# Delta-rule attention in 64-row tiles of four heads, step rows put together on TensorE, beta from 16 columns, fewer matmuls of zeros, another order of operations

### What does this kernel compute?

```python
q, k = l2n(x @ Wq) * dh**-0.5, l2n(x @ Wk)            # 16 heads of 16
v, beta = silu(x @ Wv), sigmoid(x @ Wb)               # beta: one number per token and head
S_t = S_{t-1} + k_t (beta_t * (v_t - S_{t-1}^T k_t))^T ;  o_t = S_t^T q_t      # scan over 256 tokens
x = layernorm(x + (rmsnorm(o) * o_norm_weight) @ Wo)
u = silu(causal_conv4(ctx @ in_proj.T)); dt, B, C = split(u @ x_proj.T)        # state-space layer
state_t = state_{t-1} * exp(delta_t * A) + delta_t * u_t * B_t                 # 256 channels x 16 states
x = layernorm(x + (sum_n state_t * C_t + D * u) * silu(x))
x = layernorm(x + moe(x))      # 2 shared and 16 routed experts of width 176, the best 4 weighted
```

### What was edited?

- P, U, W, G and Q use 64-row tiles of four heads, with the blocks off the diagonal set to zero: half as many matmuls. K is spread over four blocks by one ScalarE and three GpSimd operations, the solution by two of ScalarE and two of VectorE, W by four small ones of ScalarE.
- The steps' rows: TensorE writes E, P, G and Q for both parities into one bank, and ScalarE copies them through two masks. "times" and VectorE's "top" are gone.
- beta: 16 columns x @ Wb, tanh on ScalarE, spread to heads by a matmul, 0.5 t + 0.5 on VectorE; before, 256 columns and a sigmoid.
- Loads are split and all issued from one queue, K and Wb first; the identity comes late.
- du has an operation of its own on GpSimd; decays wait for delta alone.
- Matmuls of zeros: 113 in eight places before, 70 in eight places after. The scheduler gets other durations and a table of offsets (LATER).

```diff
-FILL = {("k", 0): 9, ("P0", 0): 8, ("dt", 0): 8, ("UW0", 0): 38, ("wo1", 0): 9, ("yT", 0): 26, ("x3T", 0): 12, ("score", 0): 3}
+FILL = {("b", 0): 9, ("dt", 0): 3, ("UW0", 0): 34, ("sum", 6): 3, ("sum", 7): 3, ("yT", 0): 4, ("x3T", 0): 11, ("score", 0): 3}
...
-            k = min(open_, key=lambda k: (ways[k][0], -way[k] - AHEAD[stage(k[1])]))
+            k = min(open_, key=lambda k: (ways[k][0] + LATER.get(k, 0.0), -way[k]))
...
             sp.dma_start(xk[:, :, :], xk_d.rearrange("(k p) n -> p k n", p=P)).then_inc(s_xk, 16)
-            sp.dma_start(const[:, :], const_d).then_inc(s_const, 16)
-            sp.dma_start(qvb[:, :, :], qvb_d.rearrange("(k p) n -> p k n", p=P)).then_inc(s_qvb, 16)
+            sp.dma_start(wq[:, :, :], wq_d.rearrange("(k p) n -> p k n", p=P)).then_inc(s_wq, 16)
+            sp.dma_start(const[:, 0:C_ALL - P], const_d[:, 0:C_ALL - P]).then_inc(s_const, 16)
+            sp.dma_start(cx[:, :], ctx_d).then_inc(s_ctx, 16)
...
+            def tile_k_rest():
+                pool.wait_ge(s_k, 1)
+                for g in range(1, 2 * HT):
+                    pool.tensor_scalar(tile_k[:, :, g, :], ekq[:, :, C:2 * C], head_swap[:, g:g + 1], None, ALU.mult).then_inc(s_tile_kp, 1)
...
                 if name[0] == "P":
...
-                        mm = products(o, slice(W3 * j, W3 * j + W3), tile_k[:, m, :, :], ekq[:, m, :], 1)
+                        for r in (slice(0, 2 * TP), slice(2 * TP, P)):
+                            mm = pe.matmul(o[r, W3 * j:W3 * j + W3], tile_k[r, m, :, :].rearrange("p g n -> p (g n)"), ekq[r, m, :],
+                                           start=True, stop=True, skip_group_check=True)
...
                 if name[:2] == "GQ":
...
-                    pe.matmul(o[:, 0:4 * CQ * C].rearrange("p (m k n) -> p m k n", k=2, n=C), ident, eq, start=True, stop=True)
+                    for odd in range(2):
+                        pe.matmul(ways[:, odd], ident, eq, start=(odd == 0), stop=True, skip_group_check=True)
                     for j in range(2 * CQ):
                         m = 2 * CQ * q + j
-                        mm = products(o, slice(2 * C * j, 2 * C * j + 2 * C), tile_w[:, m, :, :], vkp[:, m, C:W3], 1, False)
+                        for r in (slice(0, 2 * TP), slice(2 * TP, P)):
+                            mm = pe.matmul(o[r, :].rearrange("p (o m n) -> p o m n", o=2, m=2 * CQ)[:, :, j, :],
+                                           tile_w[r, m, :, :].rearrange("p g n -> p (g n)"),
+                                           vkp[r, m, 2 * C:4 * C].unsqueeze(1).broadcast_to([2 * TP, 2, 2 * C]), start=False, stop=True, skip_group_check=True)
+                    mm.then_inc(s_base, 1)
+                    pe.wait_ge(s_base, q + 1)
+                    for t in range(NT):
+                        r = slice(TP * t, TP * t + TP)
+                        mm = pe.matmul(ways[r, t % 2], ident[r, r], vkp[r, ms, 2 * C:4 * C].rearrange("p m (k n) -> p m k n", k=2),
+                                       start=True, stop=True, skip_group_check=True)
...
-                if name == "times":
-                    act.wait_ge(s_kc, NQ)
-                    for odd in range(2):
-                        for g in range(HT):
-                            act.activation(steps[:, odd, :, :, g, :], vkp[:, :, C:W3].rearrange("p m (k n) -> p m k n", k=2), ACT.Copy,
-                                           scale=time_mask[:, HT * odd + g:HT * odd + g + 1]).then_inc(s_times, 1)
+                if name[:3] == "top":
+                    q = int(name[3])
+                    o = take(name.replace("top", "GQ"))[:, :].rearrange("p (o m k n) -> p o m k n", o=2, k=2, n=C)
+                    for g in range(HT):
+                        act.activation(steps[:, :, 2 * CQ * q:2 * CQ * q + 2 * CQ, :, g, :], o, ACT.Copy,
+                                       scale=head_mask[:, g:g + 1]).then_inc(s_top, 1)
...
+                if name[:2] == "UW":
+                    for g in range(2 * HT):
+                        act.activation(tile_w[:, 2 * CQ * q:2 * CQ * q + 2 * CQ, g, :].rearrange("p (h m) n -> p h m n", h=2), o, ACT.Copy,
+                                       scale=swap_minus[:, g:g + 1]).then_inc(s_tile_w, 1)
...
-                    signal(act.activation(beta_kc[:, :], take("b")[:, :], ACT.Sigmoid), s_beta, 1, "b")
+                    signal(act.activation(tanh_b[:, :], take("b")[0:H, 0:L], ACT.Tanh, scale=0.5), s_tanh, 1, "b")
+                    nc.scalar.preload_act_table_set(LN_EXP)
...
-                if name[:3] == "top":
-                    for odd in range(2):
-                        for g in range(HT):
-                            to = steps[:, odd, 2 * CQ * q:2 * CQ * q + 2 * CQ, :, g, :]
-                            note(dve.scalar_tensor_tensor(out=to, in0=o, scalar=state_mask[:, HT * odd + g:HT * odd + g + 1],
-                                                          in1=to, op0=ALU.mult, op1=ALU.add))
```

More of the change, by code:

```diff
@@ L77 @@
 BLOCK, FETCH = 128, 3.75
-SSM = ("decay", "dbu", "scan", "add", "sum", "bc")
-AHEAD = {"ssm": 0.0, "else": 20.0}
+W_ENGINE = "act"
+LOADS = dict(xk=5.4, wq=.9, const=.5, ctx=.9, wv=1.0, rest=1.0, late=2.5)
 POOL_DBU = range(0, 4)
+LATER = {
+    ("act", "decay", 1): 1, ("act", "decay", 7): 12.3, ("act", "dt", 0): -7, ("act", "kn", 0): 3.5, ("act", "mv12", 0): 12,
+    ("act", "mv3", 0): -20.3, ("act", "mv6", 0): -1.5, ("act", "mv8", 0): -17.2, ("act", "ors0", 0): 0.6,
+    ("act", "osq0", 0): -0.3, ("act", "q", 0): 1.9, ("act", "tables", 0): 8, ("act", "tile_t", 0): -0.6,
+    ("act", "top1", 0): 1.6, ("act", "top2", 0): 0.3, ("dve", "add", 3): -0.6, ("dve", "add", 4): -1.5,
+    ("dve", "add", 6): 15.5, ("dve", "dbu", 7): 8, ("dve", "osum0", 0): -2.5, ("dve", "scan", 6): 5.5,
[3 rows of a table added]
+    ("pool", "dbu", 2): 8, ("pool", "dbu", 3): 8, ("sp", "bc", 0): 4.8,
+}
 IDLE_BANK, IDLE_N = 7, 512
-FILL = {("k", 0): 9, ("P0", 0): 8, ("dt", 0): 8, ("UW0", 0): 38, ("wo1", 0): 9, ("yT", 0): 26, ("x3T", 0): 12, ("score", 0): 3}
-def stage(name):
-    return "ssm" if name in SSM else "else"
+FILL = {("b", 0): 9, ("dt", 0): 3, ("UW0", 0): 34, ("sum", 6): 3, ("sum", 7): 3, ("yT", 0): 4, ("x3T", 0): 11, ("score", 0): 3}
 class Plan:
@@ L100, in __init__ @@
         self.ops, self.turns, self.ins = {}, {}, {}
-        self.order = {e: [] for e in ("pe", "act", "dve", "pool", "sp")}
+        self.order = {e: [] for e in ("pe", "act", "dve", "pool", "sp", "load")}
     def op(self, engine, name, which, us, after=(), takes=(), frees=(), lag=0.0, ins=0):
@@ L169, in play, with attention @@
         self.done = done
[L172 to L180, removed]
-    ssq = op("pe", "ssq", 0, 1.0, [q], takes=["ssq"], ins=2)
[L182 to L190, removed]
+def attention(op, eye, conv, loads):
+    b = op("pe", "b", 0, .5, [loads["xk"]], takes=["b"], ins=2)
+    k = op("pe", "k", 0, 2.0, [b], takes=["k"], ins=8)
+    b = op("act", "b", 0, 1.7, [b, loads["const"]], frees=["b"])
+    beta = op("pe", "beta", 0, .5, [b, loads["ctx"]], takes=["beta"], ins=2)
+    k = op("act", "k", 0, .7, [k, b])
+    ssk = op("pe", "ssk", 0, 1.0, [k, loads["const"]], takes=["ssk"], ins=2)
+    r = op("act", "kn", 0, 1.5, [ssk], frees=["ssk"])
+    kn = op("dve", "kn", 0, .7, [r], frees=["k"])
+    q = op("pe", "q", 0, 2.0, [loads["wq"]], takes=["q"], ins=8)
+    q = op("act", "q", 0, .7, [q])
+    ssq = op("pe", "ssq", 0, 1.0, [q], takes=["ssq"], ins=2)
+    qn_a = op("act", "qn", 0, 1.5, [ssq, r], frees=["ssq"])
+    qn = op("dve", "qn", 0, .7, [qn_a, eye], frees=["q"])
+    tile_k = op("act", "tile_k", 0, .7, [kn])
+    beta = op("dve", "beta", 0, .7, [beta], frees=["beta"])
+    u = op("act", "u_tables", 0, 1.3, [qn_a])
+    u = op("act", "u", 0, .7, [conv, u])
+    bt = op("dve", "bt", 0, 1.1, [beta])
+    v = op("pe", "v", 0, 1.9, [loads["wv"], ("pe", "P3", 0)], takes=["v"], ins=8)
+    v = op("act", "v", 0, .7, [v, u], frees=["v"])
@@ L191, in attention @@
     v = op("act", "tables", 0, 1.3, [v])
     vt = op("dve", "vt", 0, .7, [v])
+    vv = op("pool", "vv", 0, 1.0, [vt])
     p, d, a = tile_k, qn, None
+    tile_kp = op("pool", "tile_k", 0, 2.7, [kn])
     for w in range(NQ):
[L195 to L203, removed]
+        p = op("pe", f"P{w}", 0, .75, [p, qn, tile_kp], takes=[f"P{w}"], ins=32)
+        d = op("dve", f"P{w}", 0, .62, [p, d, beta])
+        a = op("act", f"P{w}", 0, .4, [d, a], frees=[f"P{w}"])
+    s = op("dve", "solve0", 0, 5.3, [d])
+    s = op("dve", "solve1", 0, 6.9, [s])
+    s = op("dve", "solve2", 0, 2.15, [s, bt])
@@ L204, in attention @@
+    wos = op("act", "wos", 0, .75, [a])
+    tile_t = op("act", "tile_t", 0, 1.4, [s])
+    tile_td = op("dve", "tile_t", 0, 1.2, [s])
     uw, tw, gq, top, copy, step, out = [], [], [], [], [], [], []
     for q in range(NQ):
[L206 to L209, removed]
+        uw.append(op("pe", f"UW{q}", 0, .9, [tile_t, tile_td, a, vv, *uw[-1:]], takes=[f"R{q}"], ins=32))
```

(144 more changed lines are left out.)

124 lines of the change are left out of this document (60 added, 64 removed), and 3 rows, old and new, of the table LATER.

### What does the profiler show before the change?

One profiled execution on the slowest core, in us unless ns is written; L12 is line 12 of the kernel. 1 busy time (PEld: TensorE's weight loads), 2 busy tenths in 40 slices (PEclk: granted clock), 3 DMA queues, 4 the chain that ended last, 5 costly groups with the idle time before them and its releaser, 6 DMA issues. The chain is left out here.

```text
span 139.5 us, 3726 instructions; the slowest of 8 cores (137.4 to 139.5 us)
## 1 busy us (share of the span) xinstructions
PE 109.0 (78%) x1593; PEld 72.1 (52%) x1596; DVE 84.0 (60%) x162; ACT 50.5 (36%) x106; POOL 19.8 (14%) x19
## 2 busy tenths in 40 slices
PE   6489991999925925498996897529999998999950
PEld 2076561744404615366665763427444567788730
DVE  0035634389993596987999679984521877253021
ACT  3001896499935813065257503204001013011400
POOL 0000000000079999100000000030002000000001
PEclk9977999999996595555555559995999999999998
DMA  2999993000849860000000698998100000000001
GB/s 53 243 277 306 309 350 127 5 16 9 145 131 252 262 111 5 5 0 5 5 5 5 120 211 195 265 289 276 60 0 0 5 2 0 0 0 0 0 0 38
DMA packets 8650, 14.24 MB, mean 102 GB/s; under 512 B 641, under 2 KB 6331, under 8 KB 8507
## 3 DMA queue, kind: packets, MB, share of 16 engines
q1 hardware_dynamic: 8203, 13.64, 36.3%
q10 hardware_dynamic: 432, 0.38, 0.9%
HBM read 13.86 MB, written 0.16 MB: 101 GB/s over the span
## 5 line engine op out<-in xcount | busy, mean ns | idle before, releaser
L592 PE MATMUL bank<-zeros 128*128 128x512 bf16 x110 | 27.1, 400 | 1.4 <-DVE zeros L1248 1.2
L1044 DVE TENSOR_TENSOR_SCAN hst_all<-decay,hst_all 128x1024 f32<-128x1024 f32 x8 | 20.4, 2544 | 1.3 <-POOL hst_all L444 1.2
L592 PEld LDWEIGHTS bank<-zeros 128*128 128x128 bf16 x113 | 11.2, 101 | 14.6 <-issue 2.3
L856 ACT ACTIVATE decay<-delta,neg_a 128x255 f32<-128x255 f32 x32 | 13.6, 495 | 6.2 <-DVE hst_all L1044 4.7
L582 PE MATMUL bank<-hst_all,const 128*128 128x256 f32 x32 | 13.4, 576 | 2.8 <-DVE hst_all L1050 2.8
L745 PE MATMUL bank<-w,x3T 128*128 128x352 f32 x36 | 11.8, 464 | 0.0
L609 PE MATMUL bank<-mv,steps 64*32 64x16 f32 x496 | 9.7, 212 | 2.6 <-ACT mv L906 2.1
L514 POOL TENSOR_SCALAR ln_r<-ln_mv 128x1 f32<-128x1 f32 (+1 forms) x3 | 0.7, 222 | 77.4 <-DVEq L1007 41.3
L767 PE MATMUL bank<-w,hst_all 128*128 128x256 f32 (+1 forms) x50 | 11.6, 381 | 0.1
L582 PEld LDWEIGHTS bank<-hst_all,const 128*128 128x128 f32 x32 | 8.7, 290 | 5.3 <-DVE hst_all L1050 3.6
L444 POOL TENSOR_TENSOR hst_all<-du,bc_b 128x1024 f32<-128x1024 f32 x4 | 11.3, 2853 | 0.1
(11 more groups left out here) (136 smaller groups left out, 140.7 us busy)
## 6 DMA issues: line engine op xcount, KB each, us to landing
w<-in_w SPq DMA_DIRECT2D x3, 1056.0 KB, 16.5
bc_b<-scr_x SPq DMA_DIRECT2D x4, 512.0 KB, 10.6
w<-in_w SPq DMA_DIRECT2D x1, 1664.0 KB, 18.4
early<-in_b SPq DMA_DIRECT2D x1, 1584.0 KB, 11.9
w<-in_w SPq DMA_DIRECT2D x1, 1536.0 KB, 22.2
bc_c<-scr_x SPq DMA_DIRECT2D x4, 256.0 KB, 11.7
early<-in_qvb SPq DMA_DIRECT2D x1, 768.0 KB, 10.0
late<-in_late SPq DMA_DIRECT2D x1, 528.0 KB, 10.9
```

The costliest lines, as they stand in the source:

```text
L592: pe.matmul(bank[IDLE_BANK][:, 0:IDLE_N], zeros[:, 0:P], zeros[:, :], start=True, stop=True)
L856: act.activation(decay[i % 2][:, n, e, 1:L], delta[:, e, 1:L], ACT.Exp, scale=neg_a[:, e, NS * i + n:NS * i + n + 1]).then_inc(s_decay, 1)
L1044: dve.tensor_tensor_scan(h, flat(decay[i % 2][:, :, :, :]), h, 0.0, ALU.mult, ALU.add).then_inc(s_scan, 1)
```

### What were the times without the change?

| | before |
|---|---|
| time, median of 3 runs (us) | 142.47 (140.81 to 142.66) |
| profiled execution: its time, its span (us) | 141.84, 139.5 (core 6) |
| spans of the 8 cores (us) | 137.4 to 139.5 |
| TensorE matmul busy (us) | 109.0 (78%) |
| VectorE, ScalarE, GpSimd busy (us) | 84.0, 50.5, 19.8 |
| matmuls of zeros (L592) | 110, 27.1 us |
| VectorE scans (L1044) | 8, 20.4 us |
| VectorE, part of the steps' rows (L1158) | 16, 6.6 us |
| small matmuls of the steps and outputs (L609) | 496, 9.7 us |
| expert matmuls L745, L767 | 36 and 50, 11.8 and 11.6 us |
| granted clock of TensorE, 18 to 32, 62 to 75, 110 to 125 us | 1.00, 0.50, 1.00 |

### What was predicted before the run?

One chain through several engines was taken to set the time, with no engine full. Savings of 5 + 6 + 4 = 15 us, less 1 us for a lower clock, gave 142.5 - 14 = 128.5 us, range 121 to 137.

### Faster or slower?

Change in run time: -3.8%.

The changed kernel takes 136.66 us (median of 4 runs, 136.52 to 140.91) against 142.56 us of the kernel before: ratio 0.9616, 95% interval 0.9528 to 0.9704, some 5.5 us. All ratios here compare fast runs alone: in some executions of either kernel some cores show a lower clock than the others and the time is some per cent longer, as in the 140.91. 128.5 us was forecast, with a range from 121 to 137.

A forecast was written before the change was run, and what follows sets the result against it.

The forecast's parts named there:

- the three terms of the forecast: Savings on the path: 5 us before the solve, 6 us in the recurrent stage, 4 us before the transposes of y; 15 us.
- the two for the attention: Savings of 5 us before the triangular solve and 6 us in the recurrent steps and their way in.
- The tail, 4 us: Between the sums and the transposes of y: 25 matmuls of zeros on the chain, four remaining, six among the sums; 4 us saved.
- The stage before the solve, 5 us: P on TensorE before VectorE's triangular solve: halved matmuls and k's normalisation ahead of q's work save some 5 us.
- Half as many matmuls should take about 4 us: P products, 19.09 to 27.10 us, 8.0 us before: halving the matmuls should bring them to about 4 us.
- named those copies as a risk: Before the solve: the saving of some 5 us would be less if GpSimd is slow with its three copies of K.
- 1 us for a lower clock elsewhere: Of the 15 us saved, 1 us was given back for a lower clock in places.
- The recurrent stage, 6 us: First step to last outputs, 29.4 us before, and its way in: less VectorE work and fewer issue gaps save 6 us.
- may become the tight engine: Recurrent stage: ScalarE takes over the copies beside decays and state copies, so it may fill up and give part back.
- The strongest way to the other side: Expert stage: with few zeros the clock stays at 0.50, two large groups double, about 152 us; slower was given 0.07.

### Why was the prediction right in its direction and wrong in its size?

128.5 us was forecast; the kernel takes 136.66, against 142.56 before. The main cause of the gain is the zeros taken off the chain in front of the transposes of y, worth 4.1 us on the slowest core. Of the three terms of the forecast this one held; of the two for the attention, 11 us together, nothing was left on that core when the last outputs ended.

**The tail, 4 us: held, and it is the main cause of the gain.** 25 matmuls of zeros stood on the chain between the last sums and the transposes of y. From the end of the last sum to the transposes it was 5.45 us (97.70 to 103.15) and is 1.35 (96.92 to 98.27). From the start of the last three sums, with the zeros that now stand among them, it was 10.0 us and is 6.0. Taking 22 of those zeros out of the kernel before, and nothing else, gives ratio 0.9653, 5.0 us; the whole change gives 0.9616, 5.5 us. Putting 26 back into the changed kernel, for the 10 that it has there, took it from 0.9606 to 0.9795, 2.7 us; in another set of runs that kernel had come to 0.9606 as well, with an interval from 0.9505 to 0.9708. So these zeros are worth 2.7 to 5.0 of the 5.5 us, and with 26 in both kernels the changed one was still some 2.9 us faster (0.9795). VectorE's last product with C ends at 92.45 us instead of 95.91, though its first scan started later; this fits the 6.6 us of "top" that VectorE no longer has, but was not tried by itself.

**The stage before the solve, 5 us: failed.** "Half as many matmuls should take about 4 us" takes half of the 8.0 us of P by its number of instructions. But those 8.0 us were not the time of 256 products. The products took 3.35 us (2.01 + 0.46 + 0.88), and a gap of 2.81 us and eight other matmuls stood between them:

```profile
24.29 1.99 PE L626 MATMUL bank<-early 128*128 128x256 f32 x8
```

P's 128 products in 64-row tiles took 5.94 us, 46 ns each, and started 1.8 us later, at 20.91, because TensorE stood 5.71 us for GpSimd's three copies of K (4.69 us). The forecast had named those copies as a risk and given them no time. The solve began at 27.41 us, before at 27.69: 0.3 us earlier, not 5. The 4 us were right for P at the clock that it had in the kernel before, 1.00. In the changed kernel the granted clock was 0.50 from 20.9 to 23.4 us, after 5.7 us in which TensorE had nothing to do: the zeros that stood ahead of P were gone too. With 22 zeros put there P ran at 1.00 and took 3.94 us. The Trainium skill's page "TensorE: Matmul & The Clock Gate" (Part 1, What's actually happening) says that the throttled state is the default and activity releases it. The trace agrees: 0.50 behind the idle stretch, 1.00 behind the zeros. The forecast had weighed what few zeros do to the clock of the expert stage, where it stayed at 1.00, and gave 1 us for a lower clock elsewhere; ahead of P, and of U and W, it cost 3.8 us of TensorE's time.

**The recurrent stage, 6 us: failed, by an order and in its size.** The first step was at 55.68 us instead of 55.06, and the last outputs ended at 86.25 instead of 84.45: 1.8 us later, not 6 earlier. VectorE did lose its work on the steps' rows, and TensorE's gaps marked "issue" fell from 10.0 to 1.0 us in all (waits of core 6). But the new order issues the broadcast load that the first state inputs need last of four. GpSimd stood 5.6 us for it, the first scan started at 52.97 us instead of 47.38, the decays wait for the scans, and the copies of the recurrent state stand behind the decays in ScalarE's queue, so TensorE's third step stood 5.06 us. With nothing changed but that load's place in the order, the kernel took 0.9316 of the kernel before instead of 0.9606, about 4.1 us less (between 2 and 6 by the two intervals, on two chips), and the stall ahead of the third step was at most 0.6 us. Even then the stage from the first step to the last outputs took 25.1 us (median of the cores), against 28.5 in the changed kernel and 28.3 before: 3.2 us less than before, not 6. The prediction had said that ScalarE "may become the tight engine"; it was not full (55.0 of 133.8 us busy), it was in order. The Trainium skill's page "TensorE: Matmul & The Clock Gate" (Architectural detail: the array is 16× 32×32, not 1× 128×128) says that ScalarE's queue is strictly first in, first out. The trace agrees: the second step had ended at 59.53 us, and the copy of its result, at 66.01, comes behind the decay of 64.40, ahead of which ScalarE had stood idle for 5.25 us. The load's place comes from its offset of 4.8 in the table LATER, which has 39 entries; the forecast does not speak of the order of the loads.

**The strongest way to the other side, 152 us by a clock at 0.50 in the expert stage: did not come.** The granted clock there is 1.00 from 95 to 125 us in the changed kernel, and 1.00 from 100 to 125 us in the kernel before with only the 22 zeros gone.

**What follows for the sum.** Of the 8 us by which the forecast was too low, about 4.1 are the late load. The clock ahead of P, U and W accounts for 3.8 us of TensorE's time (5.94 - 3.94 and 4.79 - 3.00), but giving it back did not shorten the kernel: with the load in order it took 0.9316 of the kernel before, and with zeros ahead of P and of U and W as well, 0.9305. The median core did gain, from 128.2 to 126.8 us, and lost part of the 3.8 us in a stall of 2.5 us ahead of the third step; the slowest took 131.0 and 132.6. That slowest core was late from the start (P at 23.37 us, on the earliest core at 19.15) and shows a gap of 2.7 us with no releaser in the sums, at a clock of 0.65; the cause of this gap was not isolated.

### What carries over to other kernels?

Look on the chain for work whose result nobody needs: 22 matmuls of zeros in one place cost 5.0 us of 143. Zeros put where TensorE waits anyway did shorten the products behind them (P from 5.94 to 3.94 us), but not this kernel. When an order comes out of a scheduler, check for each first consumer that its load is issued first: one load out of place cost about 4.1 us and showed up three engines away, as a wait of TensorE for ScalarE. A count of instructions is not a time: 256 products in 32-row tiles took 3.35 us, half as many in 64-row tiles 3.94 with the clock held and 5.94 without. Before halving a stretch of the timeline, see what it holds.

### What did the runs show of the hardware?

- A product in a 64-row tile (64 x 48, float32) took 31 ns at a granted clock of 1.00 (3.94 us for 128) and 46 ns when part of it ran at 0.50 (5.94 us). In the kernel before, 32-row products (32 x 48) ran at 12 ns each in a row (2.01 us for 169, at 1.00), but with a gap marked "issue" of 2.81 us between two such rows.
- The first load comes at different times on the cores of one launch: the first matmul that needs it ran 4.70 us after the start of the span on core 3 and 6.89 us on core 1 of the changed kernel, and their spans are 127.9 and 132.6 us.
- A scan of VectorE took 4.35 and 4.42 us when it started while GpSimd formed state inputs (50.50 to 62.22 us; the second scan ran on to 64.36), and 2.28 us after GpSimd had ended.
